# A transformer block in one kernel: the attention batch steps laid out anew across ScalarE, VectorE, GpSimd and TensorE

### What is the reference?

```python
def _adaln(x, c, Wss, bss):
    mu = jnp.mean(x, axis=-1, keepdims=True)
    var = jnp.mean((x - mu) ** 2, axis=-1, keepdims=True)
    h = (x - mu) * jax.lax.rsqrt(var + LN_EPS)
    ss = _linear(jax.nn.silu(c), Wss, bss)
    s, sh = jnp.split(ss, 2, axis=-1)
    return (1.0 + s)[:, None, :] * h + sh[:, None, :]
...
h = _adaln(x, t_vec, Wss1, bss1)
qkv = _linear(h, Wqkv, bqkv).reshape(B, L, 3, nh, hd)
...
scores = jnp.einsum('bhqd,bhkd->bhqk', q, k) / jnp.sqrt(jnp.asarray(hd, x.dtype))
scores = scores + attn_mask + attn_bias
scores = jnp.where(key_padding_mask[:, None, None, :], big_neg, scores)
w = jax.nn.softmax(scores, axis=-1)
attn_out = jnp.einsum('bhqk,bhkd->bhqd', w, v)
attn_out = attn_out.transpose(0, 2, 1, 3).reshape(B, L, H)
x = x + _linear(attn_out, Wproj, bproj)
h2 = _adaln(x, t_vec, Wss2, bss2)
m = _linear(jax.nn.gelu(_linear(h2, Wmlp1, bmlp1), approximate=False), Wmlp2, bmlp2)
return x + m
```

### What was edited?

- v is taken out of PSUM, and copied into its place beside the ones, by ScalarE; two spare tiles alternate.
- The token norm of the first layer is one activation with scale and bias on ScalarE; VectorE makes the bias -mean x rstd (`shift_of`).
- The first layer's modulation shift is no longer added to h. Its product with the qkv weights is computed once for all batches (`bias_products`, `add_qkv_bias`) and added to q, k and the attention output as a bias of the batch. ScalarE writes the rounded high h straight from the transposes, and VectorE takes the low part from the same place.
- The bias of the projection becomes a matmul of ones with a small row; GpSimd's `add_b_proj` and all its calls go.
- The value products go by eight heads, not four, behind all of a batch's probabilities in part: a second tile holds the probabilities of four more pairs, so that a batch's are all kept.
- The jobs have new places in the eight steps: the norm's statistics run three batches ahead, not two, q is made at the end of the batch before, the normalisation, the projection and the residual of a batch come later, in the steps of the next two. The end of the attention stage is written out.

The diff, cut (removed runs of over four lines, the new semaphores and the prologue are among what is left out; unchanged helpers too):

```diff
-        v_next = sb("v_next", [P, TT, H])
+        v_next = [sb("v_next0", [P, TT, H]), sb("v_next1", [P, TT, H])]
...
+        with nc.sbuf_tensor("more_probs", [P, 8, 2, S], F32) as more_probs:
+            probs_of_pair = [probs[:, 2 * p:2 * p + 2] for probs in (probs_t, more_probs) for p in range(4)]
...
-                    if u == 3 and not first:
-                        rstd(b + 2)
+                    if u == 11 and nxt3:
+                        rstd(b + 3)
...
+            def normalize_x(i, b):
+                act.wait_ge(ln_shift, i + 1)
+                wait(act, x_transposed, i)
+                act.nop(nofuse=True)
+                xb = tokens[:, bass.ds(b, 1)].rearrange("p o t c -> p (o t) c")
+                for t in range(TT):
+                    act.activation(xhat[:, t], xb[:, t], ACT.Identity, scale=ln_rs[:, t:t + 1],
+                                   bias=ln_nm[:, t:t + 1]).then_inc(xhat_ready, 1)
...
-            def round_q(b):
-                act.wait_ge(q_products, b + 2)
+            def scale_high(b):
+                act.wait_ge(x_transposed, b + 1)
+                wait(act, h_split, b)
+                wait(act, v_products, b)
+                act.nop(nofuse=True)
                 for t in range(CT):
...
+                    act.activation(hT_hi[:, t], job_y[:, t], ACT.Identity,
+                                   scale=mod[:, t, bass.ds(b, 1)]).then_inc(h_rounded, 1)
+            def evacuate_v(b, ps, spare):
+                act.wait_ge(v_products, b + 1)
+                wait(act, v_installed, b - 1)
+                act.activation(v_next[spare][:], ps[:], ACT.Copy).then_inc(v_evacuated, 1)
+            def install_v(b, spare):
+                act.wait_ge(v_evacuated, b + 1)
+                wait(act, attended, 2 * b)
+                act.activation(v_ones[:, :, :, 0:D], v_next[spare][:].rearrange("p t (h d) -> p t h d", d=D),
+                               ACT.Copy).then_inc(v_installed, 1)
+            def round_qk(b, part, first_col, products, rounded):
+                act.wait_ge(products, b + 2)
                 for t in range(CT):
-                    wait(act, parts_saved[t], 64 * b)
-                    act.activation(qk[:, K_HI, t], job_y[:, t], ACT.Identity,
-                                   bias=b_qk_col[:, CT + t:CT + t + 1]).then_inc(k_rounded, 1)
+                    act.wait_ge(parts_saved[t], 64 * b)
+                    act.nop(nofuse=True)
+                    act.activation(qk[:, part, t], job_y[:, t], ACT.Identity,
+                                   bias=qkv_bias[:, first_col + t, bass.ds(b, 1)]).then_inc(rounded, 1)

             def exp_unit(b, p, half):
                 act.wait_ge(transposed, PAIRS * b + p + 1)
                 if half == 0:
-                    wait(act, attended, GROUPS * b + p // 2 - 1)
-                pair = probs_t[:, 2 * (p % 4):2 * (p % 4) + 2].rearrange("p j t (q r) -> p (j t q) r", r=P)
-                act.activation(pair[:, :, 64 * half:64 * half + 64],
+                    wait(act, attended, 2 * b - 1 + p // 4)
+                act.activation(probs_of_pair[p].rearrange("p j t (q r) -> p (j t q) r", r=P)[:, :, 64 * half:64 * half + 64],
                                trans_ps[half][:].rearrange("p j (t r) -> p (j t) r", r=64), ACT.Exp).then_inc(exp_done, 1)

             def evacuate_attn(b, j):
-                act.wait_ge(attended, GROUPS * b + 2 * j + 2)
+                act.wait_ge(attended, 2 * b + j + 1)
                 wait(act, o_transposed, 2 * b)
                 act.activation(attn_t[:, 2 * j:2 * j + 2], attn_ps[:], ACT.Copy).then_inc(attn_evacuated, 1)

             def round_attn(b):
                 act.wait_ge(n_transposed, b + 1)
                 wait(act, proj_products, b)
-                act.activation(attnT_hi[:], job_x[:], ACT.Copy).then_inc(n_rounded, 1)
+                act.nop(nofuse=True)
+                for t in range(CT):
+                    act.activation(attnT_hi[:, t], job_x[:, t], ACT.Identity,
+                                   bias=qkv_bias[:, 4 + t, bass.ds(b, 1)]).then_inc(n_rounded, 1)
...
-            def batch(b, prev=True, cur=True, nxt=True, nxt2=True, chunk=None, qk=True, w2_part=None):
+            def batch(b, odd, prev=True, prev2=True, nxt=True, nxt2=True, chunk=None, w2_part=None):
                 for s in range(PAIRS):
...
+                    if s == 0 and nxt:
+                        round_qk(b + 1, Q_HI, 0, q_products, q_rounded)
+                    if s == 1 and prev:
+                        evacuate_attn(b - 1, 0)
+                    if s == 1 and prev2:
+                        round_attn(b - 2)
+                    if s == 2 and nxt:
+                        round_qk(b + 1, K_HI, CT, k_products, k_rounded)
+                    if s == 4 and nxt:
+                        evacuate_v(b + 1, job_y, 1 - odd)
+                    if s == 5 and prev:
                         evacuate_attn(b - 1, 1)
-                    if s == 3 and not cur:
-                        gelu_part(0, 0)
-                        gelu_part(0, 1)
-                        gelu_part(0, 2)
+                        install_v(b, odd)
+                    if s == 6 and nxt2:
+                        scale_high(b + 2)
+                    if s == 6 and chunk is not None:
+                        modulate(B + chunk, chunk, 1)
+                    for half in range(2):
+                        if s >= 3:
+                            exp_unit(b, s - 3, half)
+                        elif prev:
+                            exp_unit(b - 1, s + 5, half)
                     if s == 3 and nxt2:
-                        modulate(b + 2, b + 2, 0)
+                        normalize_x(b + 2, b + 2)
                     if s == 3 and chunk is not None:
...
+                        normalize_x(B + chunk, chunk)
...
+            def shift_of(i):
+                dve.wait_ge(ln_rstd, i + 1)
+                wait(dve, xhat_ready, 2 * i)
+                dve.scalar_tensor_tensor(ln_nm[:], ln_mv[:, :, 0], -1.0, ln_rs[:], ALU.mult, ALU.mult).then_inc(ln_shift, 1)
...
+            def split_scaled(b):
+                dve.wait_ge(h_rounded, 2 * b + 2)
+                dve.nop(nofuse=True)
+                for t in range(CT):
+                    last = dve.scalar_tensor_tensor(hT_lo[:, t], job_y[:, t], mod[:, t, bass.ds(b, 1)],
+                                                    hT_hi[:, t].bitcast(F32), ALU.mult, ALU.subtract)
+                last.then_inc(h_split, 1)
...
+            def add_qkv_bias(n, t0, t1, products):
+                dve.wait_ge(bq_scaled, 1)
+                dve.wait_ge(products, 1)
+                dve.tensor_tensor(qkv_bias[:, t0:t1], scores_ps[2][:, 1, t0 * B:t1 * B].rearrange("p (t b) -> p t b", b=B),
+                                  b_qkv_col[:, t0:t1].unsqueeze(2).to_broadcast([P, t1 - t0, B]),
+                                  ALU.add).then_inc(qkv_bias_ready, 1)
...
             def split_attn(b):
-                dve.wait_ge(n_rounded, b + 1)
-                dve.tensor_tensor(attnT_lo[:], job_x[:], attnT_hi[:].bitcast(F32), ALU.subtract).then_inc(n_split, 1)
+                dve.wait_ge(n_rounded, 2 * b + 2)
+                dve.nop(nofuse=True)
+                for t in range(CT):
+                    last = dve.scalar_tensor_tensor(attnT_lo[:, t], job_x[:, t], qkv_bias[:, 4 + t, bass.ds(b, 1)],
+                                                    attnT_hi[:, t].bitcast(F32), ALU.add, ALU.subtract)
+                last.then_inc(n_split, 1)

             def first_residual(b):
                 dve.wait_ge(proj_products, b + 1)
-                dve.wait_ge(x_biased, b + 1)
                 xb = tokens[:, bass.ds(b, 1)].rearrange("p o t c -> p (o t) c")
-                dve.tensor_tensor(xb, job_y[:], xb, ALU.add).then_inc(x1_ready, 1)
+                dve.tensor_tensor(xb, job_x[:], xb, ALU.add).then_inc(x1_ready, 1)
...
-            def batch(b, prev=True, cur=True, nxt=True, nxt2=True, chunk=None, qk=True):
+            def split_h2(c):
+                wait(dve, up_products, 4 * c)
+                round_h(c)
+                split_modulated(c)
+            def batch(b, prev=True, prev2=True, nxt=True, nxt2=True, nxt3=True, chunk=None, chunk_next=None):
                 for s in range(PAIRS):
-                    if cur:
-                        bias_and_max(b, 2 * s)
-                        bias_and_max(b, 2 * s + 1)
-                    if s == 0 and not qk:
+                    bias_and_max(b, 2 * s)
+                    bias_and_max(b, 2 * s + 1)
+                    if s == 0 and nxt:
                         split_q(b + 1)
-                    if s == 0 and nxt2 and qk:
-                        dve.wait_ge(x_loaded, 16 * (b + 3))
-                        ln_moments_of(b + 2, b + 2)
+                    if s == 0 and nxt2:
+                        shift_of(b + 2)
                     if s == 0 and chunk is not None:
...
+                        shift_of(B + chunk)
```

(177 more changed lines are left out.)

286 lines of the change are left out of this document (82 added, 204 removed).

### Where does the old version spend its time?

The page is one execution under the profiler, slowest core; times in us unless marked ns, Lnnn a source line. Parts: engine busy times, 40 slices in busy tenths (PEclk is TensorE's granted clock), DMA queues, the critical chain, the costliest instruction groups (busy, mean ns, idle before and its releaser), DMA issues.

```text
span 596.1 us, 19111 instructions
## 1 busy us (share of the span) xinstructions
PE 535.0 (90%) x6243; PEld 464.2 (78%) x6243; DVE 469.2 (79%) x1671; ACT 278.6 (47%) x570; POOL 346.5 (58%) x336
## 2 busy tenths in 40 slices
PE   3869887998998898998988988898999999999998
PEld 3856775776776776776766776577999999999998
DVE  6757978889989899899899899966556765766564
ACT  2315645555556546555556556554332243234240
POOL 2557878789788788788788798891121112112100
PEclk9856999999999999999999999899999999999999
DMA  8677567586686685685685774500000000100011
GB/s 294 174 146 115 128 104 131 116 126 141 122 124 133 123 134 124 123 136 126 120 133 127 123 139 113 87 20 1 19 18 33 20 18 18 35 18 18 18 35 36
DMA packets 39538, 56.13 MB, mean 94 GB/s; under 512 B 5272, under 2 KB 32344, under 8 KB 39512
## 3 DMA queue, kind: packets, MB, share of 16 engines
q1 hardware_dynamic: 38672, 54.84, 46.8%
q10 hardware_dynamic: 840, 0.95, 0.5%
HBM read 34.76 MB, written 20.99 MB: 94 GB/s over the span
## 4 chain that ended last, share of the span: by engine, by line
PE 46%; DMA 16%; DVE 15%; SPq 14%; issue 8%; DVEq 1%; ACT 0%; POOL 0%; POOLq 0%
DMA stack<-qk_parts 10%; DVE shifted L631 7%; SPq L224 7%; DMA qk_parts<-qk 5%; PE attn_ps L800 5%; PE attn_ps L799 5%; PE attn_ps L801 5%; SPq L244 4%; PE scores_ps L849 4%; PE scores_ps L799 3%; SPq L237 3%; PE scores_ps L801 3%; PE scores_ps L800 3%; PE attn_ps L879 3%; PE trans_ps L799 3%
## 5 line engine op out<-in xcount | busy, mean ns | idle before, releaser
L308 POOL TENSOR_TENSOR shifted<-shifted,row_max 128x512 f32<-128x512 f32 x256 | 271.2, 1084 | 66.0 <-DVE row_max L631 65.2
L631 DVE CUSTOM_DVE_ANT_0 shifted<-scores_ps,bias 128x256 f32<-128x256 f32 x512 | 185.4, 416 | 31.1 <-PE scores_ps L849 30.5
L407 ACT ACTIVATE probs_t<-trans_ps 128x512 f32<-128x512 f32 x256 | 139.0, 596 | 131.3 <-PE trans_ps L865 128.7
L849 PE MATMUL scores_ps<-stack 49*128 49x256 f32 x512 | 67.2, 340 | 28.1 <-DVE row_max L631 17.1
L865 PE MATMUL trans_ps<-ident,shifted 64*128 64x64 f32 x2048 | 88.8, 227 | 0.7 <-issue 0.4
L297 POOL TENSOR_TENSOR ln_rs<-ln_ve,minus_half 128x2 f32<-128x2 f32 x32 | 22.7, 708 | 112.2 <-DVE ln_ve L521 112.1
L384 ACT ACTIVATE hT<-job_y,mod 128x256 f32<-128x256 f32 x64 | 32.6, 560 | 117.2 <-PE job_y L808 110.3
L865 PEld LDWEIGHTS trans_ps<-ident,shifted 64*128 64x128 f32 x2048 | 81.4, 143 | 3.6 <-issue 1.7
L849 PEld LDWEIGHTS scores_ps<-stack 49*128 49x128 f32 x512 | 41.0, 193 | 49.1 <-issue 43.2
L879 PE MATMUL attn_ps<-probs_t,v_ones 128*32 128x256 f32 x1024 | 71.1, 397 | 1.2 <-ACT probs_t L407 1.2
L799 PE MATMUL attn_ps<-w_hi,gelu_hi 128*128 128x256 f32 x240 | 68.6, 286 | 0.0
(11 more groups left out here) (137 smaller groups left out, 1233.8 us busy)
## 6 DMA issues: line engine op xcount, KB each, us to landing
stack<-qk_parts SPq DMA_DIRECT2D x192, 128.0 KB
qk_parts<-qk SPq DMA_DIRECT2D x128, 128.0 KB
tokens<-in_x_dram SPq DMA_DIRECT2D x16, 256.0 KB, 5.0
out_dram<-result SPq DMA_DIRECT2D x15, 256.0 KB, 2.1
probs_t<-in_L_cond_Wmlp_dram SPq DMA_DIRECT2D x1, 1024.0 KB, 8.6
result<-in_L_cond_Wmlp_dram SPq DMA_DIRECT2D x4, 256.0 KB, 5.0
stack<-pad_scores SPq DMA_DIRECT2D x64, 4.0 KB
shifted<-in_L_cond_Wqkv_dram SPq DMA_DIRECT2D x1, 768.0 KB, 6.4
```

Source lines behind the costliest of these rows:

```text
L308: pool.tensor_tensor(s, s, row_max[:, u, :].unsqueeze(2).to_broadcast([P, 2, S]), ALU.subtract).then_inc(shift_done, 1)
L407: act.activation(pair[:, :, 64 * half:64 * half + 64], trans_ps[half][:].rearrange("p j (t r) -> p (j t) r", r=64), ACT.Exp).then_inc(exp_ ...
L631: dve.tensor_tensor_reduce(out=shifted[:, u % 8, qt], in0=scores_ps[SCORE_BANKS[u]][:, qt], in1=bias[:, qt], scale=1.0, scalar=-FLT_MAX, o ...
L849: last = pe.matmul(scores_ps[SCORE_BANKS[2 * p + half]][:, qt], stack[rows, p // 4, 0, p % 4, qt * P:(qt + 1) * P], stack[rows, p // 4, 1, ...
```

### How fast was the old version?

| | |
|---|---|
| median of 3 runs | 595.91 us (593.05 to 596.32) |
| profiled execution | 597.88 us, span 596.1 us |
| PE busy | 535.0 us, 90% |
| PEld busy | 464.2 us, 78% |
| DVE busy | 469.2 us, 79% |
| ACT busy | 278.6 us, 47% |
| POOL busy | 346.5 us, 58% |

### What was expected?

VectorE and the q/k round trip through memory were taken as nearly tied limits, TensorE next. From 595.9 us, minus 21 in the loop, plus 6 for tail and prologue, came 581; predicted 582 us, range 566 to 600.

### What happened to the run time?

Change in run time: +3.9%.

| | before | after |
|---|---|---|
| median | 595.02 us (593.05 to 596.32) | 617.45 us (616.33 to 621.0) |
| ratio | | 1.039, 95% interval 1.0334 to 1.0446 |
| span of the profiled execution | 596.1 us | 614.5 us |
| first scores of the first batch | 32.7 us | 42.0 us |
| first scores of the third batch | 79.6 us | 86.9 us |

The kernel became 3.9% slower. Of the 18.4 us between the two profiled executions, 7.3 lie ahead of the third batch, 7.7 in the loop and 3.4 behind it.

The account below looks back on a forecast made before the run.

Parts of the forecast that it names:

- 21 us gained in the loop: Attention loop: a batch falls from 22.7 to about 21.3 us, 1.4 x 15 = 21 us gained.
- 4 lost in the tail: After the last scores: two batches, not one, unfinished (one projection, two value products), about +4 us.
- 2 in the prologue: Prologue, ahead of the loop: the added bias products cost about +2 us.
- the term that failed: Attention loop: q split some 3 us earlier, q saves clear the queue first, k saves land 1.5 us sooner.
- 4 us of queue: Memory round trip: of 16.7 us from q split's end to stack landing, over 4 pass in the save queue.
- The loop through memory: Attention loop: q and k saved, read back, next scores wait; a limit nearly tied with VectorE, 22.7 us a batch.
- the next limit: Attention loop: TensorE, busy 215 of 240 us, bounds the batch next, near 20.5 us.
- VectorE's relief: Attention loop: norms, high h, value bias and copy leave VectorE, 3.5 us a batch, about 0.2 us given back.
- strongest way to slower: Loop: ScalarE and TensorE wait over the shared job buffer, k split later, batch stays 22.7 us: 602 us; slower overall 0.21.

### Why was the prediction wrong?

The forecast was 582 us, from 21 us gained in the loop, 4 lost in the tail and 2 in the prologue. The kernel took 617.45 us against 595.02.

**The main cause of the slowdown is TensorE's clock, for which the prediction had no term.** The change lets TensorE arrive at a batch's first scores 1.6 to 2.7 us ahead of the stack (the rows of q and k read back from memory) that the scores read (1.0 at the last of the 13 loop batches); before, from the fifth batch on, it arrived 0.6 us ahead at most. Behind that wait the granted clock fell from 1.00 to 0.50 in nine of 13 loop batches, and in the last. The low clock lay on the 32 value products of eight heads, which took 3.33 us instead of 1.86 in the batch shown, and these stand ahead of the k products, from which the next stack is made. So the k split (VectorE's making of the low part of k, behind which k is saved to memory) began 9.69 us behind the first scores, not 8.06, and the batch took 24 us, not 22.4. With 14 matmuls of no use put into the wait, and nothing else changed, the clock stayed at 1.00 and the kernel took 602.47 us instead of 617.45: 15.0 of the 22.4 us that the change had cost. The 13 loop batches took 291.6 us in place of 304.2, and the part behind them 220.5 in place of 223.4.

The Trainium skill tells of this in "TensorE: Matmul & The Clock Gate", section "HAM oscillation — how this bites in real kernels": a loop in which TensorE waits for a DMA in every turn can start every turn at the low clock. The trace agrees in part: the low clock stood behind the wait in nine of 13 batches, not in every one, and the waits here were shorter than those of the page's example.

**What the clock reacts to isn't settled.** Waits of 1.58, 1.75 and 1.90 us at the heads of three batches of the changed kernel were followed by no fall. In a version of the kernel before with less work on VectorE, waits of 1.1 to 1.5 us were followed by none, one of 1.74 us was. The kernel before waited 2.18 and 1.75 us at its third and fourth batch without a fall. And with the k products put first the clock fell in five batches that had no wait for the stack at all, with the same waits of 1.2 and 0.4 us for VectorE as three batches in which it didn't fall.

**The gain in the loop was mis-sized: 21 us forecast, 5 us there at full clock (296.5 us for 13 batches before, 291.6 with the clock kept).** The prediction put the q split (the same for the low part of q) a pair of scores sooner, so that the k saves would find an empty queue and land 1.5 us sooner, and forecast a batch of 21.3 us. That is the term that failed. In an undisturbed batch of the changed kernel the first scores of the next batch come 14.33 us after the start of the k split, before it was 14.52; the k split begins after 8.06 us, before 8.24. The sums are 22.39 and 22.76 us: 0.4 us a batch. The save that the loading waits for still landed 3.0 us after its issue, with or without q saves ahead of it. The prediction read the chain from the q split through the queue as 4 us of queue that an earlier q split would clear. But the k split lay beside that queue, and ended at 226.9 us, 0.1 us before SyncE was done with issuing the q saves. The k split and the two k saves that the loading waits for, before and then after (start us, us, what):

```profile
226.02 0.87 DVE L604 SCALAR_TENSOR_TENSOR qk<-job_y,bias_cols,qk 128x256 fp32r<-128x256 f32 x2
...
227.25 0.61 SPq L224
...
228.06 3.03 DMA qk_parts<-qk
```

```profile
217.16 0.80 DVE qk L681 x2
...
218.16 0.61 SPq L235
...
218.97 3.02 DMA qk_parts<-qk
```

From the end of the k split to the start of the last of these saves it was 1.17 us before and 1.01 us after: the earlier q split gave 0.16 us, not 1.5.

**The loop through memory wasn't the only limit either.** With the k products put ahead of the value products the k split began after 6.5 us and the stack was there in time, and the batches at full clock still took 22.6 us: VectorE then waited 2.7 us a batch for TensorE's scores, and TensorE 1.9 us for VectorE. The prediction took TensorE's 20.5 us of work for the next limit and left out its waits for the other in-order streams, about 2 us on top.

**VectorE's relief was smaller than forecast, and worth little by itself.** 3.3 us net were forecast; its busy time in a batch fell from 20.91 to 18.55 us, 2.4. A term was overlooked: the new bias of the norm, two elements to a partition, takes 0.74 us in the loop (0.16 us in the prologue with GpSimd idle). With 0.9 us less on VectorE and nothing else changed, the kernel before took 596.15 us against 594.8 (ratio 1.0026): the time goes into the wait for the stack.

**The prologue was mis-sized.** Forecast were 2 us; the first scores came 9.3 us later and the third batch 7.3 us. The per-batch bias products take 7.0 us on the chain ahead of the first q products. With a quarter of them the first scores came 3.5 us sooner; with the clock kept as well, 4.2 us sooner, and the total was 3.1 us lower (600.99 against 604.12 us, with spreads that overlap). ScalarE's norm of the second batch ahead of the rounding, the other suspect on the chain, was worth nothing when moved (604.12 against 602.47 us). About 5 us of the delay stay unexplained by a run. The trace of the version without most of these products places them: the split ahead of the first saves on the chain ended at 24.1 us, not 20.8, and from there to the first scores it was 13.7 us, not 11.9. A part is that the first transposes of x come 1.3 us later (7.96 us in the changed kernel against 6.70), behind ScalarE's issue of loads.

**The tail was put at +4 us, for the batches left unfinished, and took 3.4 us more, but not for that reason alone.** The changed kernel had two stretches of low clock behind the loop (from 392.4 and 430.0 us), the kernel before one (from 383.1). With the wait for the stack filled and the clock at 1.00 there the tail took 220.5 us against 220.0, without that one stretch; three versions of the change with one stretch, as before, took 222.1 to 222.2. So at the same clock the new tail is 2.2 us longer, and the second stretch cost the other 1.2. That the unfinished batches are what makes the 2.2 us no run shows.

The forecast's strongest way to slower named a k split later than laid out, at 602 us. It was later, by 1.6 us, through the clock, not through waits on the shared buffer, and that made the loop longer than the 22.7 us that this way allowed for.

### What carries over to other kernels?

Where a loop is paced by a round trip through memory, faster engines don't shorten it: they gather their slack in one wait, and if that wait is TensorE's, look at the granted clock behind it. Ask what stands right behind the wait: work at half clock on the way to the next transfer lengthens the loop that caused the wait. And before an engine's relief is counted as a gain, follow one turn of the loop by its own offsets (here first scores to k split, k split to next scores) and see which of the two the change shortens; a second chain of the same length may lie behind it.

### What did the runs show of the hardware that was not expected?

- Useless matmuls in a wait made the kernel 15.0 us faster (617.45 to 602.47), though TensorE then had 235 us of work in 240.
- A VectorE operation here can spend most of its time behind GpSimd, whatever its size. In the kernel before, the first of a batch's two norms began 0.32 us into one of GpSimd's subtractions, took 0.87 us and ended 0.15 us behind it, in each of 14 batches; the second, with GpSimd idle, took 0.40 us (start us, us, engine, line):

```profile
157.84 1.04 POOL L308 TENSOR_TENSOR shifted<-shifted,row_max 128x512 f32<-128x512 f32 x1
...
158.16 0.87 DVE L528 TENSOR_SCALAR xhat<-tokens,ln_mv,ln_rs 128x256 f32 x1
...
158.96 0.40 DVE L528 TENSOR_SCALAR xhat<-tokens,ln_mv,ln_rs 128x256 f32 x1
```

  So fewer columns saved little: a cast of 128x512 took 796 ns and of 128x32 818 ns; a copy 790 and 546 ns; a norm of 256 columns 637 and of 16 columns 519 ns, as the mean of both; while the add that reads PSUM fell from 691 to 192 ns. GpSimd was busy 0.83 of the batch (18.92 of 22.76 us). No run here moved GpSimd's work away. The Trainium skill, "GPSIMD Engine Reference", section "1. Specifications", says that GpSimd's SBUF interfaces are shared with VectorE, with contention for certain of its instructions; the trace fits that.
